# Reordering the opening of a fused attention-mix and mixture-of-experts kernel: two tiles first, contexts and small tasks moved

### What does this kernel compute?

```python
# x: (4, 512, 512), ctx_512: (4, 512, 128)
def xattn(x, adj, W, b):
    Wi, Wj = W[:, :D], W[:, D:]
    si = jnp.einsum('bnd,d->bn', x, Wi[0])
    sj = jnp.einsum('bnd,d->bn', x, Wj[0])
    xij = jax.nn.sigmoid(si[:, :, None] + sj[:, None, :] + b[0])
    return 0.6 * xij + 0.4 * adj
...
x = x + xattn(ctx_512, layernorm(x), W, b)
x = x + ffn(layernorm(x), gate_w, expert_gate_up, expert_down, shared_gate_up, shared_down, shared_gate_vec)
# ffn: a shared expert (SI = 1408) with a sigmoid gate, plus the top 4 of 16 experts (I = 352) for each token
```

### What does the change do?

The loads change order: context block 0 goes first on the SyncE queue, with the bias behind it, and the pair of attention weight vectors goes on the ScalarE queue ahead of x tiles 0 and 1. VectorE handles the x moments, the first chain, x1 and the second chain for tiles 0 and 1 alone, and the same for tiles 2 and 3 behind them (`first_chain(pair)`). The two memsets of the router weights and the three low parts of weight chunk 0 go from VectorE to GpSimd. On TensorE the third context block goes behind the first half of the gate product, and of the fourth block si goes behind the first half of the up product and sj behind the transposes of tiles 2 and 3. ScalarE's copies of sj move accordingly.

```diff
--- before.py
+++ after.py
@@ -317,9 +317,6 @@
 
         @block.sync
         def _(sp):
-            sp.dma_start(w_ij_sb[:, :], w_ij).then_inc(small_in, 16)
-            sp.dma_start(bias_sb[:, :], bias).then_inc(small_in, 16)
-
             def load_ctx(b):
                 sp.dma_start(ctx_sb[:, b * S:(b + 1) * S], ctx_t[:, b * S:(b + 1) * S]).then_inc(ctx_in[b], 16)
 
@@ -364,6 +361,7 @@
                 sp.dma_start(out[t * P:(t + 1) * P, :], rows_of(t)).then_inc(out_st[t // GROUP], 16)
 
             load_ctx(0)
+            sp.dma_start(bias_sb[:, :], bias).then_inc(small_in, 16)
             load_x0(sp, 2)
             load_x0(sp, 3)
             load_chunk(0)
@@ -492,6 +490,7 @@
                     nc.scalar.activation(weights[0:rows, bass.ds(base + off, width)],
                                          stage[0:rows, j, 0:width], ACT.Copy).then_inc(hi_done, 1)
 
+            act.dma_start(w_ij_sb[:, :], w_ij).then_inc(small_in, 16)
             load_x0(act, 0)
             load_x0(act, 1)
             act.wait_ge(consts, 1)
@@ -506,16 +505,16 @@
             h_rows(1)
             shared_ht_hi(0)
             shared_ht_hi(1)
-            keep_sj(2)
             act.wait_ge(router_in, 16)
             act.wait_ge(rw_zero, 2)
             nc.scalar.activation(rw_both[:, :, 0:LOGITS], rw_stage[:, :, :], ACT.Copy).then_inc(rwhi_done, 1)
             nc.scalar.activation(rw_hi[:, :, 0:LOGITS], rw_stage[:, :, :], ACT.Copy).then_inc(rwhi_done, 1)
+            keep_sj(2)
             h_rows(2)
             h_rows(3)
-            keep_sj(3)
             shared_ht_hi(2)
             shared_ht_hi(3)
+            keep_sj(3)
 
             for s in range(SLOTS):
                 if s + 1 < SLOTS:
@@ -706,13 +705,14 @@
                                                 op0=ALU.mult, op1=ALU.mult))
                     v.tensor_scalar(c1, c1, MIX / 2, None, ALU.add).then_inc(coefs_ready, 1)
 
-            def first_chain():
-
-
-                r, var, t = rstd[:, 0, 0:GROUP], newton[:, 0, 0, 0:GROUP], newton[:, 1, 0, 0:GROUP]
-                rsqrt(r, var, t, mv[:, 0, 0:GROUP, 1], EPS)
-                v.tensor_scalar(tall[:, :], r, (1.0 - MIX) * 2 / MIX, 2 / MIX, ALU.mult, ALU.add).then_inc(talls_ready, 1)
-                dve.wait_ge(talls_ready, 1)
+            def first_chain(pair):
+
+
+                c = slice(pair * PAIR, (pair + 1) * PAIR)
+                r, var, t = rstd[:, 0, c], newton[:, 0, 0, c], newton[:, 1, 0, c]
+                rsqrt(r, var, t, mv[:, 0, c, 1], EPS)
+                v.tensor_scalar(tall[:, c], r, (1.0 - MIX) * 2 / MIX, 2 / MIX, ALU.mult, ALU.add).then_inc(talls_ready, 1)
+                dve.wait_ge(talls_ready, pair + 1)
 
             def first_coefs():
                 then(v.scalar_tensor_tensor(out=coef[:, 1, 0:GROUP], in0=mv[:, 0, 0:GROUP, 0], scalar=MIX - 1.0,
@@ -995,8 +995,6 @@
             dve.wait_ge(small_in, 32)
             dve.wait_ge(consts, 1)
             v.tensor_scalar(wj_rep[:, :], ones[:, :], w_ij_sb[:, 1:2], None, ALU.mult).then_inc(wj_ready, 1)
-            v.memset(rw_both[:, :, :].bitcast(F32), 0.0).then_inc(rw_zero, 1)
-            v.memset(rw_hi[:, :, :].bitcast(F32), 0.0).then_inc(rw_zero, 1)
 
             def keep_si(b):
 
@@ -1006,29 +1004,30 @@
                                 ALU.mult).then_inc(si_ready, 1)
 
 
-            x_tiles(range(GROUP))
+            x_tiles(range(PAIR))
             keep_si(0)
-            first_chain()
+            first_chain(0)
             x1_tiles(range(PAIR))
             pair_chain(0)
-            shared_lo(0, range(PARTS - 1))
-            for b in range(1, BLOCKS - 1):
-                keep_si(b)
-            x1_tiles(range(PAIR, PAIR + 1))
+            x_tiles(range(PAIR, GROUP))
+            keep_si(1)
             shared_ht_lo(0)
             shared_ht_lo(1)
-            x1_tiles(range(PAIR + 1, GROUP))
+            first_chain(1)
+            x1_tiles(range(PAIR, GROUP))
             pair_chain(1)
+            keep_si(2)
             first_coefs()
-            keep_si(BLOCKS - 1)
-            shared_lo(0, range(PARTS - 1, PARTS))
             shared_ht_lo(2)
             shared_ht_lo(3)
+            keep_si(BLOCKS - 1)
             dve.wait_ge(rwhi_done, 2)
             v.tensor_tensor(rw_both[:, :, RT_LO:RT_LO + LOGITS], rw_stage[:, :, :], rw_hi[:, :, 0:LOGITS],
                             ALU.subtract).then_inc(rwlo_done, 1)
 
             for s in range(SLOTS):
+                if s == 0:
+                    dve.wait_ge(shlo_done, PARTS)
                 if s + 1 < SLOTS:
                     shared_lo(s + 1)
                 for g, base in BASE.items():
@@ -1253,20 +1252,23 @@
                           stop=True).then_inc(counts_done, 1)
 
 
-            def context(b):
+            def context_si(b):
 
                 pe.wait_ge(ctx_in[b], 16)
                 for t in range(b * GROUP, (b + 1) * GROUP):
                     ins = pe.matmul(ps_si[b][:, t:t + 1], ctx_sb[:, t * P:(t + 1) * P], w_ij_sb[:, 0:1],
                                     start=True, stop=True)
                 ins.then_inc(si_done, 1)
+
+            def context_sj(b):
                 pe.matmul(ps_sy[b][:, :], wj_rep[:, :], ctx_sb[:, b * S:(b + 1) * S],
                           start=True, stop=True).then_inc(sj_done, 1)
 
             pe.wait_ge(wj_ready, 1)
             pe.wait_ge(small_in, 32)
-            for b in range(BLOCKS - 1):
-                context(b)
+            for b in range(PAIR):
+                context_si(b)
+                context_sj(b)
             pe.wait_ge(idents, 4)
             pe.wait_ge(tanh_ready, GROUP)
             transpose_rows(0)
@@ -1275,15 +1277,19 @@
 
             first, second = slice(0, BLOCK // 2), slice(BLOCK // 2, BLOCK)
             pe.wait_ge(htlo_done, PAIR)
+            pe.wait_ge(si_ready, PAIR)
             pe.wait_ge(shlo_done, 1)
             gate_or_up(0, 0, first)
-            context(BLOCKS - 1)
+            context_si(2)
+            context_sj(2)
+            pe.wait_ge(shlo_done, 2)
+            gate_or_up(0, 1, first)
+            context_si(BLOCKS - 1)
             pe.wait_ge(sj_ready, PAIR)
             transpose_rows(PAIR)
             pe.wait_ge(si_ready, BLOCKS - 1)
             transpose_rows(PAIR + 1)
-            pe.wait_ge(shlo_done, 2)
-            gate_or_up(0, 1, first)
+            context_sj(BLOCKS - 1)
             pe.wait_ge(htlo_done, GROUP)
             gate_or_up(0, 0, second).then_inc(gate_done, 1)
             gate_or_up(0, 1, second).then_inc(up_done, 1)
@@ -1397,12 +1403,18 @@
                    allow_small_or_imprecise_dtypes=True)
             g.iota(tile_no[:, :], pattern=[[1, SLOT_COLS]], base=0, channel_multiplier=0,
                    allow_small_or_imprecise_dtypes=True).then_inc(consts, 1)
+            g.memset(rw_both[:, :, :].bitcast(F32), 0.0).then_inc(rw_zero, 1)
+            g.memset(rw_hi[:, :, :].bitcast(F32), 0.0).then_inc(rw_zero, 1)
 
             g.memset(slot_tab[:, :, :], 0).then_inc(idents, 1)
             pool.wait_ge(idents, 5)
             g.iota(slot_tab[:, :, 0:1].rearrange("p s o -> p (s o)"), pattern=[[0, SLOT_COLS]], base=TOKENS,
                    channel_multiplier=1).then_inc(idents, 1)
             pool.wait_ge(idents, 6)
+            for part in range(PARTS):
+                pool.wait_ge(shhi_done, part + 1)
+                g.tensor_tensor(wsh_part(0, part, 1), sh_stage[:, 0, part * H:(part + 1) * H],
+                                wsh_part(0, part, 0), ALU.subtract).then_inc(shlo_done, 1)
             pool.wait_ge(h_ready, GROUP)
             pool.dma_start(h_dram[TOKENS:TOKENS + P, :], zeros[:, :]).then_inc(pad_out, 16)
             pool.dma_start(out[TOKENS:TOKENS + P, :], zeros[:, :]).then_inc(scattered, 16)
```

### Where does the old version spend its time?

The page is one execution under the profiler, slowest core; times in us unless marked ns, Lnnn a source line. Parts: engine busy times, 40 slices in busy tenths (PEclk is TensorE's granted clock), DMA queues, the critical chain, the costliest instruction groups (busy, mean ns, idle before and its releaser), DMA issues.

```text
span 900.1 us, 19256 instructions
## 1 busy us (share of the span) xinstructions
PE 876.8 (97%) x4600; PEld 772.1 (86%) x4601; DVE 473.7 (53%) x967; ACT 397.1 (44%) x699; POOL 294.7 (33%) x374
## 2 busy tenths in 40 slices
PE   5999999999999999999999999999999999999994
PEld 3888888888888888889999999999999999999993
DVE  6787797647788755533442444434443543344221
ACT  4457465434233334423543545435444544445331
POOL 1000000000004777413444444444444444544442
PEclk9899999999999999999999999999999999999997
DMA  7734464422432373336765776667567766674442
GB/s 270 249 106 137 133 210 153 152 90 92 147 102 78 105 249 103 104 94 157 168 144 113 168 177 161 136 131 173 127 127 172 169 148 139 141 182 72 77 86 36
DMA packets 55268, 125.51 MB, mean 139 GB/s; under 512 B 8832, under 2 KB 15008, under 8 KB 55232
## 3 DMA queue, kind: packets, MB, share of 16 engines
q1 hardware_dynamic: 36352, 85.51, 28.4%
q0 software_dynamic: 18592, 39.04, 24.7%
q10 hardware_dynamic: 288, 0.52, 0.2%
HBM read 97.12 MB, written 27.94 MB: 139 GB/s over the span
## 4 chain that ended last, share of the span: by engine, by line
PE 95%; DVE 2%; DMA 1%; issue 0%; ACT 0%; POOL 0%; SPq 0%; ACTq 0%; POOLq 0%
PE ps_gu L1192 19%; PE ps_gu L1194 19%; PE ps_gu L1193 19%; PE ps_sy L1192 10%; PE ps_sy L1193 10%; PE ps_sy L1194 10%; PE ps_gu L1338 3%; PE ps_sy L1320 2%; PE ps_tr L1320 2%; DMA acc_first<-in_x 1%; DMA out_rows<-y_ring,scatter_row 1%; PE ps_tr L1211 0%; PE ps_tr L1210 0%; DVE stats L650 0%; DVE acc_first L671 0%
## 5 line engine op out<-in xcount | busy, mean ns | idle before, releaser
L1192 PE MATMUL ps_gu<-weights,ht_hi 128*128 x576 | 198.3, 344 | 0.7 <-DVE act_buf L1135 0.7
L1194 PE MATMUL ps_gu<-weights,ht_lo 128*128 x576 | 186.5, 324 | 0.0
L1193 PE MATMUL ps_gu<-weights,ht_hi 128*128 x576 | 186.4, 324 | 0.0
L1449 POOL DMA_INDIRECT out_rows<-y_ring,scatter_row x72 | 114.3, 1588 | 210.4 <-ACT y_ring L589 146.4
L1129 DVE TENSOR_TENSOR at_lo<-ps_gu,at_hi 128x384 fp32r<-128x384 f32 x72 | 40.2, 558 | 265.6 <-ACT at_hi L577 265.5
L1415 POOL DMA_INDIRECT slot_rows<-payload,slot_i x64 | 70.4, 1100 | 275.5 <-DVE slot_i L928 250.1
L1192 PE MATMUL ps_gu<-sht,wsh 128*128 128x512 f32 (+1 forms) x360 | 139.5, 388 | 1.8 <-DVE sht L750 1.8
L1193 PE MATMUL ps_gu<-sht,wsh 128*128 128x512 f32 (+1 forms) x360 | 139.0, 386 | 0.0
L1194 PE MATMUL ps_gu<-sht,wsh 128*128 128x512 f32 (+1 forms) x360 | 138.9, 386 | 0.0
L589 ACT ACTIVATE y_ring<-ps_sy,scatter_row 128x512 f32<-128x512 f32 x72 | 49.5, 687 | 167.8 <-PE ps_sy L1194 114.6
L1192 PEld LDWEIGHTS ps_gu<-weights,ht_hi 128*128 128x128 f32 x576 | 108.9, 189 | 0.9 <-issue 0.9
(11 more groups left out here) (189 smaller groups left out, 1378.8 us busy)
## 6 DMA issues: line engine op xcount, KB each, us to landing
sh_stage<-in_sh SPq DMA_DIRECT2D x44, 768.0 KB, 4.5
stage<-in_gu SPq DMA_DIRECT2D x64, 352.0 KB, 4.4
stage<-in_dn SPq DMA_DIRECT2D x32, 256.0 KB
h_rows<-hn_ring SPq DMA_DIRECT2D x16, 256.0 KB, 5.4
hn_ring<-h_rows SPq DMA_DIRECT2D x48, 64.0 KB, 2.8
out_rows<-acc_first SPq DMA_DIRECT2D x12, 256.0 KB, 2.2
stage<-in_dn SPq DMA_DIRECT2D x16, 192.0 KB, 4.1
acc_first<-in_x SPq DMA_DIRECT2D x2, 1024.0 KB, 10.0
```

Of the source, the lines that this page charges most:

```text
L1192: pe.matmul(dst, lhs_hi, rhs_hi, start=start, stop=False)
L1193: pe.matmul(dst, lhs_hi, rhs_lo, start=False, stop=False)
L1194: return pe.matmul(dst, lhs_lo, rhs_hi, start=False, stop=stop)
L1449: pool.indirect_dma_start(out, bass.IndirectOffsetOnAxis(ap=scatter_row[:, b, 0:1], axis=0), y_ring[:, b, :], None, bounds_check=TOKENS + ...
```

### How long did it take before?

| | before |
|---|---|
| median of 3 runs | 901.12 us (900.92 to 902.87) |
| profiled execution | 902.89 us, span 900.1 us |
| TensorE (PE) busy | 876.8 us, 97% |
| VectorE (DVE) busy | 473.7 us, 53% |
| ScalarE (ACT) busy | 397.1 us, 44% |
| GpSimd (POOL) busy | 294.7 us, 33% |
| waits of PE in the first 60 us | 7.5 us for the context, 1.8 us for the split of the transposed rows, 0.3 us for h |

### What was expected?

The prediction took TensorE, busy for 97% of the span, to bound the kernel. Minus 2.0 (earlier start), plus 3.7 (third context) and plus about 0.3 (low clock) gave plus 2.0 us: 903.0 us, range 900.4 to 905.0.

### Did it help?

Change in run time: +0.49%.

The changed kernel took 906.38 us (median of 6 runs, 905.41 to 907.05) against 901.82 us of the kernel before in its 6 runs (900.92 to 903.05): ratio 1.0049, 95% interval 1.0036 to 1.0062. It is slower by about half a per cent, or 3.2 to 5.6 us, and the time lies outside the range of the prediction. The profiled execution took 905.41 us, with a span of 903.6 us against 900.1 us.

A forecast was written before the change was run, and what follows sets the result against it.

The forecast's parts named there:

- the term that the prediction put at nothing: Low parts of chunk 0 moved to POOL: takes 2 us of subtractions off VectorE, too little to turn the outcome.
- the part of the loss that was forecast: TensorE's opening: third context moves from idle time onto the path, plus 3.7 us; VectorE's second chain was held hidden.
- the shift of the start of the second token half: Chunk 0, at 31.20 us before: the change is worth this event's shift alone; the work after it is the same.
- Minus 2.0: Opening: x1 of tile 0 starts 1.2 to 2.8 us earlier, first gate matmul at 19.6 to 21.2 instead of 22.36 us.
- The earlier start of x1: Tile 0 on VectorE: x1 starts at 9.6 to 11.2 us instead of 12.40, so 1.2 to 2.8 us gained.
- Plus 3.7, plus about 0.3: TensorE's opening: third context behind the first gate matmul costs 3.5 to 3.9 us; low clock adds about 0.3 us.
- the low clock: TensorE's longer stretch before the second token half: a low clock there costs about 0.3 us.
- the rows of the second pair: Tiles 2 and 3: rows come at about 28 to 29 us, 26.31 before, hidden behind the added matmuls.
- The price of the third context: TensorE's opening: 1.84 us narrow and 2.06 us wide products, less some overlap, put 3.5 to 3.9 us on the path.
- The way to the other side: Opening: inputs land sooner, third context overlaps waits the second pair imposes anyway; about 899.5 us; chance of faster 0.12.
- The sum of plus 2.0 us: Start of the second token half: minus 2.0, plus 3.7, plus about 0.3 for a low clock.

### Why was the prediction wrong?

The direction was right and the time outside the range. The kernel took 906.38 us where 903.0 us was forecast, with a range up to 905.0.

The step that failed is the term that the prediction put at nothing. It moved three subtractions of 128x512 (the low parts of weight chunk 0) from VectorE to GpSimd and held this for a small relief of VectorE, "too little to turn this". In the trace they block VectorE in the chain that the first gate matmul waits for: two operations that take 0.17 and 0.16 us took 1.13 and 1.18 us, and the second ended with GpSimd's last subtraction (16.74 and 16.72 us). With the subtractions alone put back on VectorE the kernel took 904.46 us, inside the range; the first gate matmul came at 20.97 instead of 22.86 us, and the second half of the tokens of weight chunk 0, the event behind which all variants take the same time, started at 33.34 instead of 34.75 us. That is 1.41 us. With the tile order of before and the third context early it is 1.41 us too (32.50 against 31.09 us); with the tiles in pairs and the context early it is 1.95 us (35.30 against 33.35 us). The medians, each as a ratio to the kernel before, give 1.8, 0.7 and 1.6 us for the same three pairs of kernels, so about 0.7 to 2 us is what is known of the size.

The main cause of the outcome is the part of the loss that was forecast, 2.25 of the 3.55 us by which this event moved (34.75 against 31.20 us). Two lists meet at the transposes of tiles 2 and 3, and the change made both longer. TensorE's own list got the third context behind the first gate product. VectorE's list got a second chain and x1 of tile 2 between the two pairs of tiles. With the subtractions on VectorE, the loads reordered and neither of these two parts in, the event comes at 31.09 us, and the kernel equals the one before (ratio 1.0004, interval 0.9994 to 1.0013). With the pairs alone added it comes at 33.35 us, with both at 33.34 us. With the subtractions on GpSimd it comes at 32.50 us with neither, at 35.30 us with the pairs, at 35.74 us with the late context, and at 34.75 us with both. So either part is enough for the loss, and it is paid once. 2.25 us for the two together and 1.41 us for the subtractions, less 0.1 us for what is left of the change, are the 3.55 us.

Point by point:

- That the change is worth the shift of the start of the second token half was right. In the kernel before, the changed one and all six variants, the span is that start plus 868.7 to 869.2 us.
- "Minus 2.0" stood for the first gate matmul at 19.6 to 21.2 us instead of 22.36. It came at 22.86 us, so this term was plus 0.5. The earlier start of x1 was sized well (forecast 9.6 to 11.2 us, measured 11.02 us), and with the subtractions on VectorE the gate matmul was inside the forecast, at 20.97 us: minus 1.4.
- "Plus 3.7, plus about 0.3" stood for what the stretch behind that matmul grows by. From the first gate matmul to the second half it took 8.84 us before and 11.89 us in the changed kernel, plus 3.05 us; with the subtractions on VectorE 12.37 us, plus 3.5. So with that one part put back, minus 1.4 and plus 3.5 give the 2.1 us that the prediction had as 2.0.
- Within it the low clock was not worth 0.3 us. The gate product took 2.73 us (every matmul 0.21 us behind the last) against 1.75 us before, 1.0 us more. In exchange the products of block 3 and the transposes ran faster: its wide product (sj) took 1.02 us against 2.06. The net is part of the 3.05 us and was not measured by itself.
- That the rows of the second pair, at about 28 to 29 us, are hidden behind the added matmuls was right with the subtractions on VectorE: h began at 28.73 us, and TensorE came to its transposes 0.9 us after it could have. In the changed kernel h, the normalized rows, began at 30.95 us, 2 us beyond the forecast. Where TensorE waits for h, the transposes begin 0.96 us behind its start, so h allowed them at 31.91 us, and TensorE's own list ended at 31.97 us: the two ended together.
- The price of the third context, 3.5 to 3.9 us, was about right. Where its move can be read alone, with the tiles not in pairs, it costs 3.24 us (35.74 against 32.50 us). Taken back alone from the changed kernel it gives nothing (35.30 against 34.75 us), because h then holds TensorE for 3.44 us.
- The way to the other side, in which the third context only fills waits that the second pair imposes anyway, was right on this overlap and wrong on the end: with the context early and the pairs in, the event is still 2.2 to 4.1 us later than in the kernel before.
- The sum of plus 2.0 us for the event thus stood for plus 3.55 us. The rest of the distance of 3.3 us between 906.38 us and 901.12 plus 2.0 is no mechanism that was found: 0.7 us is the base, 901.12 us in 3 runs and 901.82 us in 6, and 1.0 us is what the medians differ by beyond the profiled spans.

### What carries over to other kernels?

When work is split in two so that the first half starts earlier, follow the second half to its end: a serial chain of tiny operations costs almost the same for two tiles as for four (2.4 us each in this kernel), so splitting it doubles it, and the engine that has it twice may end last. Price two lists that meet at one event as a maximum, not a sum: in this kernel taking either the pairs or the late context back alone gained nothing (the event came 0.99 and 0.55 us later), taking both back gained 2.25 us. To find which list decides, look at the wait just ahead of the meeting point, not at a later wait that both lists pass through. A run with one part undone can't price that part while another is tied with it. An engine that looks idle is not a free place for elementwise work if its operations hold up those of the engine that they relieve.

### What did the runs show of the hardware?

GpSimd's subtractions (128x512, two inputs in SBUF, 1.26 us each) and VectorE's operations keep each other waiting, but not all of them. In the changed kernel a `TENSOR_SCALAR` and a `TENSOR_TENSOR` on 128x2 took 1.13 and 1.18 us under them; with VectorE's tile order of before put back alone (906.74 us), the operations below fell together, in the timelines of that kernel:

```profile
13.84 1.32 DVE L670 SCALAR_TENSOR_TENSOR acc_first<-acc_first,tall,tanh_ring 128x512 f32<-128x512 f32 x1
15.19 0.69 DVE L649 BATCH_NORM_STATS2 stats<-acc_first 128x6 f32<-128x512 f32 x1
```

```profile
13.34 4.16 POOL L1415 TENSOR_TENSOR wsh<-sh_stage,wsh 128x512 fp32r<-128x512 f32 x3 [9.21 <-ACT wsh L450]
```

The operation with two SBUF inputs took 1.32 us instead of 0.73, the `BATCH_NORM_STATS2` with one took its usual 0.69 us, and GpSimd itself took 4.16 us instead of 3.79. The Trainium skill, page "SBUF — State Buffer", section "SBUF: two separate sides", says that VectorE and GpSimd share one pair of ports as an exclusive lock for a whole instruction, against VectorE operations in a two-port mode or, where the GpSimd operation reads SBUF, with two SBUF inputs. By that rule, the trace agrees for the `TENSOR_TENSOR`, which ended at 16.74 us when GpSimd ended at 16.72, and for the `BATCH_NORM_STATS2`. The `TENSOR_SCALAR` has one input, so the rule needs a two-port mode for it, and no row shows that; it too ended with GpSimd in the second kernel (17.53 and 17.50 us). The size of an operation is no protection: 128x2 waited 1.0 us, 128x512 0.6 us.

TensorE's speed and the granted clock in the profile do not always agree. In the changed kernel TensorE had stood idle for 4.94 us ahead of the transposes; its first gate matmuls then come every 0.21 us (start to start), those of the second half every 0.12 us. TensorE's timeline of the changed kernel:

```profile
23.24 0.41 PE L1192 MATMUL ps_gu<-sht,wsh 128*128 128x256 f32 x1
23.45 0.41 PE L1193 MATMUL ps_gu<-sht,wsh 128*128 128x256 f32 x1
...
34.97 0.28 PE L1192 MATMUL ps_gu<-sht,wsh 128*128 128x256 f32 x1
```

The wide product of a context block tells the same: 2.06 us at 27.14 us, 1.02 us at 33.17 us. The windows of the changed kernel (window, length, busy us and instructions of PE, PEld, DVE, ACT and POOL, granted clock, DMA share, GB/s) give 1.00 all the same, and those of the kernel before, in the second fence, 0.50 at the same speed (its gate matmuls at 23.68 and 23.89 us are 0.21 us apart, and the wide product at 25.67 us took 2.06 us):

```profile
24.00:26.00 2.00, 2.00 (x12) 2.00 (x10) 1.47 (x7) 0.00 (x0) 0.00 (x0) 1.00 0.00 0
```

```profile
24.00:26.00 2.00, 2.00 (x11) 2.00 (x11) 1.65 (x11) 0.00 (x0) 0.00 (x0) 0.50 0.00 0
```

With the third context back ahead of the first transposes (907.04 us) the windows of TensorE alone (window, length, busy us and instructions, granted clock, DMA share, GB/s) do show the fall, behind 3.44 us of idle time:

```profile
26.00:29.00 3.00, 2.50 (x20) 1.00 0.01 3
29.00:32.00 3.00, 0.06 (x1) 0.69 0.00 0
32.00:35.00 3.00, 3.00 (x10) 0.50 0.95 218
```

So in the opening the spacing of equal matmuls is the better reading: 0.21 us is the lower of the two levels (1.2 GHz) and 0.12 us the upper (2.4 GHz). The Trainium skill, page "TensorE: Matmul & The Clock Gate", section "Seeing it yourself", warns that these records have been observed to be unreliable; the 1.00 beside a spacing of 0.21 us agrees. The gate half at the lower level took 2.7 us (22.86 to 25.59) against 1.75 us before, in a list that is one of the two that ended together in the changed kernel. In the kernel with the pairs, the subtractions on VectorE and the third context early, TensorE had no wait ahead of its first transposes, and all 24 matmuls of the first half came every 0.12 us (21.27 to 24.25 us).
